# A decoder layer on 8 cores: distances from SBUF, both powers first, A's value products one unit later, the last unit head by head

## The chip, the cores and the metric

One Trainium2 chip, all 8 of its cores. Each core runs the same program on its own rows; nothing passes between cores. The metric is the device time of the slowest core in microseconds. Times inside a trace count from the first instruction of that core.

## The reference, cut to what matters

`x` is 4 x 512 x 128 in f32, the context 4 x 77 x 128. Three blocks, each on a normalized `x` and added to it:

```python
x = x + attn(_layernorm(x))      # 16 heads of 8, causal
x = x + xattn(ctx, _layernorm(x))   # one head over 77 keys
x = x + ffn(_layernorm(x))       # expert by place, not by choice

# attn: every head has a gate over the distance of query and key
R = jnp.abs(pos[:, None] - pos[None, :])
R_hat = (1.0 + jnp.exp(vv)) / (1.0 + jnp.exp(vv - wv * R))
scores = jax.nn.relu(q @ k.T) * R_hat          # per head
scores = jnp.where(causal, -jnp.inf, scores)
out = softmax(scores / sqrt(hd)) @ val @ Wo + bo

# ffn: xn = layernorm(x) * ln_scale + ln_bias
x_attn = xn @ attn_w.T + attn_b + x
h = gelu(x_attn @ w1[e] + b1[e]); eo = h @ w2[e] + b2[e]
out = gelu(eo @ next_w.T + next_b)
```

## The kernel before, in words

A sequence has four blocks of 128 rows; two cores share it. Each core finishes two blocks of queries, called A and B, and holds five blocks of rows: A, Y, Z, B, X. A's queries meet A's keys (on the diagonal), and Z's queries meet Y's keys for one of the two. B's queries meet three blocks (`BW`, 384 columns). The 16 heads go in groups of four (`HG = 4`, `G = 4`), so there are eight units (`UNITS = 8`): units 0 to 3 are A's groups, 4 to 7 are B's. A unit of A has two steps of two heads each, a unit of B has four steps of one head: 8 and 16 steps.

A step passes four engines. TensorE makes the scores of the whole unit into banks 0 to 3 (`scores(u)`, L919). VectorE multiplies them with the head's gate and takes the maximum (`gate_step`, L672 for A, L678 for B) and then subtracts it (`shift`, L688, L692). TensorE turns the block (`turn_step`, L936, and adds the closed keys, L938) into bank 4 or 5 in turn, ScalarE takes the exponential (L542, L547), TensorE multiplies with the values (`values(u)`, L965). ScalarE then copies the sums out (`o_copy`, L490), TensorE turns them (`turn_context`, L973), ScalarE saves them (`ctx_save`, L498, L501). The last unit has a form of its own, with the heads' sums made by three products each (L958).

Every engine works through its own list in the order in which it is written, and semaphores hold it until what it needs is there. So a wait holds all that is written behind it. `scores(u)` waits until all of unit u-1 is gated, `values(u)` until the unit's exponentials are made and the unit before is saved.

The start. GpSimd makes the identity and two rows of distances (L285 to L290), `minus_v` (L293) once the head columns have landed, then `first_rstd(0)` and `first_rstd(1)` (L304, L305), each a power over the variances of one half of the blocks; the latter stands behind `close_gates(0)`. VectorE norms each half (L628) when its power is there. TensorE makes 16 warm-up products of the identity (`keep_warm`, L823), then the distances into bank 5 (`distances`, L830 to L833), then it turns the normed rows (L839), projects (L848 to L864), and makes scores. ScalarE makes 16 gates of 128 x 512 by a sigmoid of these distances (L429), loads the table of the exponential (L483), and begins with the exponentials. GpSimd zeroes what lies behind the diagonal in each pair of gates (`close_gates`, L326) and masks the queries of a group (`mask_heads`, L311).

The tails. Side products for the cross attention and for the last layer are made in `context_products`, `job(0)`, `job(1)` and `job(2)` within units 1 to 4. When A's attention is whole, its tail (context, output product `attn_out`, its turned form `attn_turned`, `xscore`, softmax, `xout`, norm, `xattn`, `up`, `hidden`, `down`, `next`, `act`, `y`) runs between the units of B. B's tail comes last: L999 turns the context, L1003 to L1007 are the output products with the residual as a product of the identity, L980 is `up`, L989 `down`, L1030 to L1036 the last layer. GpSimd makes the powers of the later norms (L373, L378) and `flat` (L382).

## Time and profile before

| what | us |
|---|---|
| median of 3 runs | 78.74 (77.96 to 79.13) |
| the profiled execution | 78.9 |
| its span, slowest core (core 4) | 77.2 |
| spans of the eight cores | 75.0 to 77.2 |

Busy time on core 4 within the span:

| engine | busy us | share |
|---|---|---|
| TensorE | 61.2 | 79% |
| VectorE | 41.4 | 54% |
| ScalarE | 39.8 | 52% |
| GpSimd | 22.8 | 30% |

The page of the profile has the busy shares in 40 slices of 1.93 us, in tenths (9 is 90% or more), and under them the granted clock of TensorE, also in tenths:

```profile
PE   1999961995868796799995896879996997389960
PEld 1999751683746575674683694557986995279750
DVE  0085004538993959859619947999623423511030
ACT  1510099999992756736457174484701219503610
POOL 6042028545908400000852105005082110540000
PEclk9999999659999999999999999999996599985795
```

PE is TensorE, PEld its weight load, DVE VectorE, ACT ScalarE, POOL GpSimd. The attention's units lie in slices 9 to 29, B's tail behind them. A busy TensorE is not one at its full rate, since products overlap.

### The profile page before, as it was taken

How to read it: one execution, taken by the hardware profiler on the slowest of the kernel's cores; microseconds unless marked ns; L12 is line 12 of the kernel's file. 1: busy time of each engine (PE TensorE's matmuls, PEld its weight loads, DVE VectorE, ACT ScalarE, POOL GpSimd, SP SyncE). 2: the span in 40 equal slices, each digit the busy share in tenths (PEclk: the TensorE clock that was granted, in tenths of full speed). 3: DMA queues.
4: the chain of work that ended last, by engine and by line, in shares of the span. 5: the costliest groups of instructions: out<-in, count | busy, mean ns of one | idle time of the engine just before them, and what ended most of it. 6: DMA issues, size and time to landing. Idle time of an engine off the chain costs nothing.

```text
span 77.2 us, 1650 instructions; the slowest of 8 cores (75.0 to 77.2 us)
## 1 busy us (share of the span) xinstructions
PE 61.2 (79%) x570; PEld 50.4 (65%) x570; DVE 41.4 (54%) x186; ACT 39.8 (52%) x103; POOL 22.8 (30%) x63
## 2 busy tenths in 40 slices
PE   1999961995868796799995896879996997389960
PEld 1999751683746575674683694557986995279750
DVE  0085004538993959859619947999623423511030
ACT  1510099999992756736457174484701219503610
POOL 6042028545908400000852105005082110540000
PEclk9999999659999999999999999999996599985795
DMA  0999920000000000000000000000000000000011
GB/s 9 253 172 283 302 104 0 0 0 0 8 4 0 0 0 0 0 8 0 4 4 8 0 0 0 0 0 4 8 0 0 0 0 0 0 0 0 0 34 34
DMA packets 1450, 2.40 MB, mean 31 GB/s; under 512 B 289, under 2 KB 1058, under 8 KB 1442
## 3 DMA queue, kind: packets, MB, share of 16 engines
q1 hardware_dynamic: 1154, 2.08, 10.3%
q10 hardware_dynamic: 288, 0.22, 0.9%
q8 instruction: 4, 0.07, 0.3%
q14 instruction: 4, 0.03, 0.2%
HBM read 2.17 MB, written 0.13 MB: 30 GB/s over the span
## 4 chain that ended last, share of the span: by engine, by line
PE 52%; ACT 27%; DVE 7%; issue 5%; POOL 5%; POOLq 1%; DVEq 0%; ACTq 0%
ACT gate L429 14%; PE bank L823 9%; PE bank L936 8%; PE bank L919 5%; PE bank L965 4%; PE bank L980 4%; ACT probT L547 3%; PE bank L958 3%; ACT probT L542 3%; ACT L483 2%; DVE zbuf L678 2%; PE bank L1036 1%; POOL t_rstd L378 1%; PE bank L1025 1%; PE bank L938 1%
## 5 line engine op out<-in xcount | busy, mean ns | idle before, releaser
L936 PE MATMUL bank<-ident,zbuf 128*128 128x128 f32 x80 | 13.2, 281 | 0.4 <-DVE zbuf L692 0.2
L429 ACT ACTIVATE gate<-bank,minus_v,head_in 128x512 f32<-128x512 f32 x16 | 10.8, 812 | 5.2 <-PE bank L833 5.2
L823 PE MATMUL bank<-ident 128*128 128x128 f32 x62 | 11.1, 350 | 1.6 <-POOL ident L285 1.6
L823 PEld LDWEIGHTS bank<-ident 128*128 128x128 f32 x62 | 10.6, 263 | 1.8 <-POOL ident L285 1.6
L936 PEld LDWEIGHTS bank<-ident,zbuf 128*128 128x128 f32 x80 | 8.7, 141 | 4.0 <-DVE zbuf L692 2.4
L678 DVE CUSTOM_DVE_ANT_0 zbuf<-bank,gate,max_zb 128x384 f32<-128x384 f32 x16 | 9.1, 615 | 1.6 <-PE bank L919 1.6
L547 ACT ACTIVATE probT<-bank 128x384 f32<-128x384 f32 x16 | 7.0, 491 | 4.8 <-PE bank L936 4.6
L672 DVE CUSTOM_DVE_ANT_0 zbuf<-bank,gate 128x128 f32<-128x128 f32 x32 | 7.1, 286 | 3.5 <-PE bank L919 3.5
L919 PE MATMUL bank<-kT,q_masked 32*128 32x128 f32 (+1 forms) x96 | 7.1, 401 | 1.8 <-DVE max_az L672 1.1
L965 PE MATMUL bank<-probT,v_all 128*9 128x128 f32 x136 | 5.0, 273 | 2.6 <-ACT probT L547 1.6
L938 PE MATMUL bank<-closed,ident_low 128*128 128x128 bf16 x32 | 7.0, 219 | 0.0
L542 ACT ACTIVATE probT<-bank 128x512 f32<-128x512 f32 x8 | 4.7, 594 | 3.2 <-PE bank L938 3.1
L919 PEld LDWEIGHTS bank<-kT,q_masked 32*128 32x128 f32 x96 | 3.9, 207 | 3.4 <-issue 1.9
L692 DVE TENSOR_SCALAR zbuf<-zbuf,max_b 128x384 f32<-128x384 f32 x16 | 5.6, 416 | 0.0
L965 PEld LDWEIGHTS bank<-probT,v_all 128*9 128x9 f32 x136 | 3.1, 90 | 3.7 <-issue 3.6
L326 POOL TENSOR_SCALAR_AFFINE_SELECT gate<-gate 128x256 f32<-128x256 f32 x8 | 3.3, 407 | 7.5 <-ACT gate L429 7.5
L688 DVE SCALAR_TENSOR_TENSOR zbuf<-zbuf,max_az 128x512 f32<-128x512 f32 x8 | 5.1, 685 | 0.0
L394 POOL TENSOR_SCALAR weight_b<-weight_b,head_in 128x4 f32<-128x4 f32 x4 | 1.3, 328 | 11.8 <-ACT weight_b L557 11.8
L628 DVE TENSOR_SCALAR norm<-res,mv,rstd 128x128 f32<-128x128 f32 x5 | 1.5, 384 | 5.8 <-POOL rstd L305 5.8
L311 POOL TENSOR_SCALAR q_masked<-q_plain,row_mask 128x128 f32<-128x128 f32 (+1 forms) x7 | 3.8, 557 | 2.1 <-ACT q_plain L438 2.1
L490 ACT COPY o_sb<-bank 128x256 f32<-128x256 f32 (+1 forms) x7 | 2.3, 327 | 3.6 <-PE bank L965 3.3
L370 POOL TENSOR_SCALAR weight_z<-weight_a,head_in 128x16 f32<-128x16 f32 x1 | 0.5, 512 | 10.8 <-ACT weight_a L552 10.8
(173 smaller groups left out, 115.2 us busy)
## 6 DMA issues: line engine op xcount, KB each, us to landing
w<-in_w SPq DMA_DIRECT2D x2, 512.0 KB, 7.6
side<-in_side SPq DMA_DIRECT2D x1, 384.0 KB, 5.9
res<-in_rows SPq DMA_DIRECT2D x1, 192.0 KB, 3.2
wproj<-in_proj ACTq DMA_DIRECT2D x1, 192.0 KB, 3.5
side<-in_side SPq DMA_DIRECT2D x1, 174.0 KB, 4.9
res<-in_rows SPq DMA_DIRECT2D x1, 128.0 KB, 3.3
out_x<-y_out SPq DMA_DIRECT2D x2, 64.0 KB, 1.6
head_in<-in_heads ACTq DMA_DIRECT2D x1, 20.0 KB, 3.3
```

The source lines that it names most:

```text
L429: nc.scalar.activation(gate[:, h, :], bank[:, DIST_BANK, :], ACT.Sigmoid, bias=minus_v[:, h:h + 1], scale=w_in[:, h:h + 1]).then_inc(gate_ ...
L542: nc.scalar.activation(probT[:, u % 2, 2 * i:2 * i + 2, 0:2, :].rearrange("p h k n -> p h (k n)"), bank[:, 4 + s % 2, :].rearrange("p (h n ...
L547: nc.scalar.activation(probT[:, u % 2, hl, :, :].rearrange("p k n -> p (k n)"), bank[:, 4 + s % 2, 0:BW], ACT.Exp).then_inc(exped, 1)
L672: last = dve.tensor_tensor_reduce(z[:, at], bank[:, h % HG, role * P:(role + 1) * P], gate[:, h, role * P:(role + 1) * P], 1.0, 0.0, ALU.m ...
L678: last = dve.tensor_tensor_reduce(z[:, 0:BW], bank[:, h % HG, 0:BW], gate[:, h, P:4 * P], 1.0, max_zb[:, h:h + 1], ALU.mult, ALU.max, max_ ...
L688: dve.scalar_tensor_tensor(out=blocks, in0=blocks, scalar=0.0, in1=tops.to_broadcast([P, 4, P]), op0=ALU.max, op1=ALU.subtract).then_inc(s ...
L692: dve.tensor_scalar(z[:, 0:BW], z[:, 0:BW], 0.0, max_b[:, h:h + 1], ALU.max, ALU.subtract).then_inc(shifted, 1)
L823: mm(bank[:, b, 0:P], ident[:, :], ident[:, :], start=True, stop=True)
L919: last = mm(bank[:, i, at:at + n], q_masked[quarter(i), u % G, Q_COLS[q]:Q_COLS[q] + P], kT[quarter(i), K_COLS[key]:K_COLS[key] + n], star ...
L936: last = turn(at, zbuf[:, s % ZS, k * P:(k + 1) * P], ident[:, :])
L938: last = mm(at, ident_low[:, :], closed[:, :], start=False, stop=True, skip_group_check=True)
L965: last = mm(bank[32 * i:32 * i + VW, O_BANK, at:at + P], v_all[:, role, (u % G) * HG + i, :], probT[:, u % 2, i, k, :], start=alone or n == 0,
```

## The change

- The distances stay in SBUF. GpSimd makes the fourth block of them by one operation from the second; `distances()` and its bank are gone. ScalarE's gates read `dist`.
- `first_rstd(1)` stands ahead of `close_gates(0)`; `mask_heads(0, 1)` and `closed_keys()` change places.
- The late queries get a bank of their own (5), are projected in `project(0)`, and are copied by VectorE instead of ScalarE.
- `values(u)` of A's units stands one unit later on TensorE; ScalarE's list is written out to match. The two exponentials of a unit of A stand together.
- Side products are made in one piece in unit 4; the four products of `w2` and `next_w` go from unit 4 to B's tail, into bank 2.
- A's tail stands at other places between B's units; `xprob` and `xprob_turn` come behind unit 6's exponentials and values. In unit 6 all four turns stand together.
- In the last unit VectorE gates and shifts head by head, the four turned blocks have four banks, and TensorE makes each head's values as soon as its exponential is made.
- In B's tail the residual products stand ahead of the turned context, `xscore` ahead of `up(0)`, all of `down` ahead of `fnorm_turn`, `next(0)` ahead of `xattn`. `flat` of B goes to VectorE, A's last addition to GpSimd, A's last activation ahead of B's `hidden`.
- Warm-up products: 12, 2, 2, 1, 2 instead of 16, 4, 2, 5, 4.

```diff
+    def turn_bank(s):
+        return LAST_TURNS[s - STEPS + HG] if s >= STEPS - HG else 4 + s % 2
+
+
+    TURN_BANK, K_BANK, Q_BANK, Q_LATE_BANK, V_BANK = (6, 7), 3, 4, 5, (6, 7)
     START_BANK = 0
+
+    LAST_TURNS = (4, 5, 0, 1)
...
 
-    B_TAIL_BANK = {"context_turn": 0, "attn_out": 1, "attn_turned": 2, "xscore": 3, "xprob_turn": 0, "xout": 2,
-                   "fnorm_turn": 3, "xattn": 0, "next": 0}
+    B_TAIL_BANK = {"context_turn": 3, "attn_out": 0, "attn_turned": 1, "xscore": 4, "xprob_turn": 5, "xout": 3,
+                   "fnorm_turn": 4, "xattn": 5, "next": 4}
     A_ATTN_COLS = {"attn_out": 0, "attn_turned": P}
-
-    UP_AT = ([(5, c * P) for c in range(4)], [(1 + c, 0) for c in range(4)])
-
-    WARM = {"start": 16, "turn": 4, "masked": 2, "xscore": 5, "xout": 4}
+    WEIGHT_BANK = 2
+
+    UP_AT = ([(O_BANK, c * P) for c in range(4)], [(c, 0) for c in range(4)])
+
+    WARM = {"start": 12, "turn": 2, "masked": 2, "xscore": 1, "xout": 2}
...
-            pool.tensor_scalar(minus_v[:, :], v_in, -1.0, 1.0, ALU.mult, ALU.mult).then_inc(v_negated, 1)
+            pool.tensor_scalar(minus_v[:, :], v_in, -1.0, 1.0, ALU.mult, ALU.mult).then_inc(dist_ready, 1)
+            pool.wait_ge(near_made, 1)
+            pool.tensor_scalar(dist[:, 3 * P:4 * P], dist[:, P:2 * P], far_off, 1.0, ALU.add, ALU.mult).then_inc(dist_ready, 1)
...
             first_rstd(0)
+            first_rstd(1)
             close_gates(0)
-            first_rstd(1)
             close_gates(1)
-            closed_keys()
             close_gates(2)
             close_gates(3)
+            mask_heads(0, 1)
+            closed_keys()
             close_gates(4)
-            mask_heads(0, 1)
             close_gates(5)
             mask_heads(0, 2)
             close_gates(6)
...
+                elif name == "y":
+                    pool.wait_ge(done["act"][t], 1)
+                    pool.tensor_tensor(y_out[:, t, :], act_out[:, t, :], res2[:, t, :], ALU.add
+                                       ).then_inc(done[name][t], 1)
...
+            differ(0)
             stage("merge_early", 0)
-            differ(0)
             stage("merge_late", 0)
             scale(0)
             differ(1)
             scale(1)
+            differ(2)
             stage("attn_rstd", 0)
-            differ(2)
             scale(2)
             differ(3)
             scale(3)
             for name in ("xout_rstd", "flat"):
                 stage(name, 0)
-            for name in ("attn_rstd", "xout_rstd", "flat"):
+            for name in ("attn_rstd", "xout_rstd"):
                 stage(name, 1)
+            stage("y", 0)
...
-            act.wait_ge(v_negated, 1)
-            act.wait_ge(dist_ready, 1)
+            act.wait_ge(dist_ready, 3)
             for h in range(H):
-                nc.scalar.activation(gate[:, h, :], bank[:, DIST_BANK, :], ACT.Sigmoid, bias=minus_v[:, h:h + 1],
+                nc.scalar.activation(gate[:, h, :], dist[:, :], ACT.Sigmoid, bias=minus_v[:, h:h + 1],
...
+            weights_of_b(1)
+            o_copy(G + 1)
+
+            ctx_save(G + 1)
+            exponentials(G + 2)
+            weights_of_b(2)
+            stage("xprob", 0)
+            o_copy(G + 2)
+            stage("xprob_copy", 0)
+
+            ctx_save(G + 2)
+            exponentials(G + 3, 0)
+            exponential(STEPS - 2)
+            weights_of_b(3)
+            exponential(STEPS - 1)
+
...
+            stage("act", 0)
             stage("hidden", 1)
...
+                dve.wait_ge(q_psum, 2)
+                dve.tensor_copy(q_plain[:, 2 * P:3 * P], bank[:, Q_LATE_BANK, 0:P]).then_inc(q_late, 1)
...
-            for u in range(UNITS):
-                for k, s in enumerate(steps_of(u)):
+            for u in range(UNITS - 1):
+                for s in steps_of(u):
                     gate_step(s)
-                    if u == G + 1 and k == 0:
-                        stage("context", 0)
-                    elif u == G + 2 and k == 1:
-                        stage("attn_stats", 0)
-                if u == G + 2:
-                    stage("xmax", 0)
+                if u == G + 1:
+                    stage("context", 0)
+                elif u == G + 2:
+                    stage("attn_stats", 0)
                 for s in steps_of(u):
                     shift(s)
                 if u == G - 1:
                     zmax()
                     a_differ()
+                elif u == G + 2:
+                    stage("xmax", 0)
+
+            for s in steps_of(UNITS - 1):
+                gate_step(s)
+                shift(s)
             stage("xout_stats", 0)
             context_of_b(0)
...
-            for name in ("context_copy", "attn_stats", "xmax", "xprob_copy", "xout_stats", "fnorm", "fnorm_copy",
-                         "xattn_copy"):
+            for name in ("context_copy", "attn_stats", "xmax", "xprob_copy", "xout_stats", "fnorm", "flat", "fnorm_copy",
+                         "xattn_copy", "y"):
...
+            def weight_products():
+
+                pe.wait_ge(ld_w2, 16)
+                for c in range(FC):
+                    at = FF + c * P
+                    last = mm(bank[:, WEIGHT_BANK, c * P:(c + 1) * P], w2[:, at:at + P], mat["nwT"], start=True, stop=True)
+                last.then_inc(weight_psum, 1)
...
-                    pe.wait_ge(gate_open, H)
-                else:
+                    pe.wait_ge(q_late, 1)
+                elif s < STEPS - 2:
                     pe.wait_ge(exped, s - 1)
...
+            def last_values(i):
+
+                if i == 0:
+                    pe.wait_ge(ctx_saved, UNITS - 1)
+                pe.wait_ge(exped, STEPS - HG + i + 1)
+                at = bank[:, O_BANK, 2 * P + 32 * i:2 * P + 32 * i + VW]
+                products = ((3, 1), (0, 2), (2, 0))
+                for n, (role, k) in enumerate(products):
+                    last = mm(at, probT[:, (UNITS - 1) % 2, i, k, :], v_all[:, role, H - HG + i, :],
+                              start=n == 0, stop=n == len(products) - 1)
+                if i == HG - 1:
+                    last.then_inc(pv_done, 1)
...
+            def residual(name, t):
+
+                pe.wait_ge(biased, t + 1)
+                left, right = (ident, res_bo[:, t, :]) if name == "attn_out" else (res_bo[:, t, :], ident)
+                mm(tail_bank(name, t)[:, 0:P], left[:, :], right[:, :], start=True, stop=False)
...
                 elif name == "attn_out":
-                    pe.wait_ge(biased, t + 1)
                     pe.wait_ge(done["context_copy"][t], 1)
-                    mm(b[:, 0:D], cnormT[:, t, :], mat["wo"], start=True, stop=False)
-                    last = mm(b[:, 0:D], ident[:, :], res_bo[:, t, :], start=False, stop=True)
+                    if t == 0:
+                        residual(name, t)
+                    last = mm(b[:, 0:D], cnormT[:, t, :], mat["wo"], start=False, stop=True)
                 elif name == "attn_turned":
-                    mm(b[:, 0:P], mat["wo"], cnormT[:, t, :], start=True, stop=False)
-                    last = mm(b[:, 0:P], res_bo[:, t, :], ident[:, :], start=False, stop=True)
+                    if t == 0:
+                        residual(name, t)
+                    last = mm(b[:, 0:P], mat["wo"], cnormT[:, t, :], start=False, stop=True)
...
+            def turns(u, half=None):
+                for s in steps_of(u) if half is None else halves_of(u)[half]:
+                    turn_step(s)
+
...
+
+            scores(1)
+            turns(0)
+            project(2)
+
+            scores(2)
+            turns(1)
+            values(0)
+
+            scores(3)
+            turn_context(0)
+            turns(2)
+            values(1)
+
+            scores(4)
+            turn_context(1)
+            turns(3)
+            values(2)
+            context_products()
+
+            scores(G + 1)
+            turn_context(2)
+            values(3)
+            turns(G, 0)
+            turn_context(3)
+            side_products()
+            turns(G, 1)
+            values(G)
+
+            scores(G + 2)
+            turn_context(G)
+            stage("context_turn", 0)
+            turns(G + 1, 0)
+            stage("attn_out", 0)
+            stage("attn_turned", 0)
+            turns(G + 1, 1)
+            stage("xscore", 0)
+            values(G + 1)
+
+            scores(G + 3)
+            turn_context(G + 1)
+            turns(G + 2)
+            values(G + 2)
+            stage("xprob_turn", 0)
+
+            turn_context(G + 2)
+            stage("xout", 0)
+            turn_step(STEPS - 4)
+            turn_step(STEPS - 3)
+            last_values(0)
+            turn_step(STEPS - 2)
+            last_values(1)
+            turn_step(STEPS - 1)
+            last_values(2)
+            last_values(3)
+
             stage("fnorm_turn", 0)
+            weight_products()
+            residual("attn_out", 1)
+            residual("attn_turned", 1)
             stage("context_turn", 1)
             stage("xattn", 0)
             stage("attn_out", 1)
             stage("attn_turned", 1)
+            stage("xscore", 1)
             up(0)
-            stage("xscore", 1)
-            keep_warm(O_BANK, WARM["xscore"])
+            keep_warm(B_TAIL_BANK["xprob_turn"], WARM["xscore"])
             stage("xprob_turn", 1)
             stage("xout", 1)
-            keep_warm(O_BANK, WARM["xout"])
+            keep_warm(B_TAIL_BANK["fnorm_turn"], WARM["xout"])
+            down(range(FC))
             stage("fnorm_turn", 1)
-            down((0, 1))
+            stage("next", 0)
             stage("xattn", 1)
-            down((2, 3))
             up(1)
-            stage("next", 0)
             stage("next", 1)
 
```

The order at three places. First GpSimd at the start, before: `gate` is a pair of gates being closed, `rstd` the power's two steps, `closed` and `ident_low` the closed keys.

```order
L293 TENSOR_SCALAR minus_v<-head_in 128x16
L304 TENSOR_SCALAR rstd<-mv 128x3
L305 TENSOR_TENSOR rstd<-rstd,mhalf 128x3
L326 AFFINE_SELECT gate<-gate 128x2x128
L304 TENSOR_SCALAR rstd<-mv 128x2
L305 TENSOR_TENSOR rstd<-rstd,mhalf 128x2
L326 AFFINE_SELECT gate<-gate 128x2x128
L316 MEMSET closed 128x128
L317 AFFINE_SELECT closed<-closed 128x128
L320 TENSOR_SCALAR ident_low<-ident 128x128
L326 AFFINE_SELECT gate<-gate 128x2x128 x3
```

And now:

```order
L298 TENSOR_SCALAR minus_v<-head_in 128x16
L300 TENSOR_SCALAR dist<-dist,head_in 128x128
L311 TENSOR_SCALAR rstd<-mv 128x3
L312 TENSOR_TENSOR rstd<-rstd,mhalf 128x3
L311 TENSOR_SCALAR rstd<-mv 128x2
L312 TENSOR_TENSOR rstd<-rstd,mhalf 128x2
L333 AFFINE_SELECT gate<-gate 128x2x128 x4
L318 TENSOR_SCALAR q_masked<-q_plain,row_mask 128x256
L323 MEMSET closed 128x128
L324 AFFINE_SELECT closed<-closed 128x128
L327 TENSOR_SCALAR ident_low<-ident 128x128
```

The new block of `dist` comes in, the second half's power moves ahead of all gates, and the closed keys go behind the first masked queries.

TensorE behind the turns of unit 0, from `project(2)` (`normT` and `wproj`) on; `q_masked` and `kT` are scores, `zbuf` is turned, `probT` and `v_all` are the values, before:

```order
L864 MATMUL bank<-wproj,normT 128x128 x2
L858 MATMUL bank<-normT,wproj 128x256
L965 MATMUL bank<-probT,v_all 9x128 x8
L919 MATMUL bank<-kT,q_masked 128x128 x8
L936 MATMUL bank<-ident,zbuf 128x128 x2
L938 MATMUL bank<-closed,ident_low 128x128
L936 MATMUL bank<-ident,zbuf 128x128 x2
L938 MATMUL bank<-closed,ident_low 128x128
L973 MATMUL bank<-ident,o_sb 128x128 x2
```

And now:

```order
L878 MATMUL bank<-wproj,normT 128x128 x2
L872 MATMUL bank<-normT,wproj 128x256
L927 MATMUL bank<-kT,q_masked 128x128 x8
L944 MATMUL bank<-ident,zbuf 128x128 x2
L946 MATMUL bank<-closed,ident_low 128x128
L944 MATMUL bank<-ident,zbuf 128x128 x2
L946 MATMUL bank<-closed,ident_low 128x128
L944 MATMUL bank<-ident,zbuf 128x128 x2
L946 MATMUL bank<-closed,ident_low 128x128
L944 MATMUL bank<-ident,zbuf 128x128 x2
L946 MATMUL bank<-closed,ident_low 128x128
L963 MATMUL bank<-probT,v_all 9x128 x8
```

The values of unit 0 (L965, now L963) stood ahead of `scores(2)`; now `scores(2)` (L927) comes straight behind the projection, and the values behind all turns of unit 1.

TensorE in B's tail from the turned context (`cnorm`; `flat` and `fnormT` are `xattn` of A), before:

```order
L999 MATMUL bank<-ident,cnorm 128x128
L1025 MATMUL bank<-ident,flat 128x128
L1027 MATMUL bank<-fnormT,awT_s 128x128
L1003 MATMUL bank<-side,cnormT 128x128
L1004 MATMUL bank<-res_bo,ident 128x128
L1006 MATMUL bank<-cnormT,side 128x128
L1007 MATMUL bank<-ident,res_bo 128x128
L980 MATMUL bank<-xat,w 128x128 x4
L1010 MATMUL bank<-xkey,attnT 128x77
L823 MATMUL bank<-ident 128x128 x5
L1013 MATMUL bank<-ident,xprob 77x128
L1016 MATMUL bank<-xval,xprobT 128x128
```

And now:

```order
L911 MATMUL bank<-side,w 128x128 x4
L1009 MATMUL bank<-res_bo,ident 128x128
L1009 MATMUL bank<-ident,res_bo 128x128
L1016 MATMUL bank<-ident,cnorm 128x128
L1043 MATMUL bank<-ident,flat 128x128
L1045 MATMUL bank<-fnormT,awT_s 128x128
L1021 MATMUL bank<-side,cnormT 128x128
L1025 MATMUL bank<-cnormT,side 128x128
L1028 MATMUL bank<-xkey,attnT 128x77
L991 MATMUL bank<-xat,w 128x128 x4
L849 MATMUL bank<-ident 128x128
L1031 MATMUL bank<-ident,xprob 77x128
```

The products of `side` with `w` and those of `res_bo` come ahead of the turned context, `xkey` times `attnT` ahead of `xat` times `w`, and of five warm-up products one is left.

## Rows read from the trace of the kernel before

**Rows 1.** Cores: span in us and mean granted TensorE clock of core 1 and core 4.

```profile
core 1: 75.7 us, clock 0.952
...
core 4: 77.2 us, clock 0.924
```

**Rows 2.** Timeline of ScalarE at the start: start us, us, instruction, idle before it.

```profile
9.54 10.82 ACT L429 ACTIVATE gate<-bank,minus_v,head_in 128x512 f32<-128x512 f32 x16 [5.19 <-PE bank L833]
20.38 1.28 ACT L483 ACT_TABLE_LOAD   x1
```

**Rows 3.** Timeline of TensorE's products up to 24 us, same columns.

```profile
1.58 6.58 PE L823 MATMUL bank<-ident 128*128 128x128 f32 x32 [1.58 <-POOL ident L285]
...
13.30 0.44 PE L839 MATMUL bank<-ident,norm 128*128 128x128 f32 x2 [2.50 <-DVE norm L628]
13.86 0.89 PE L848 MATMUL bank<-normT,wproj 128*128 128x256 f32 x2
...
23.50 0.62 PE L965 MATMUL bank<-probT,v_all 128*9 128x128 f32 x16 [0.95 <-ACT q_plain L438]
```

**Rows 4.** Timeline of GpSimd up to 26 us, same columns.

```profile
4.21 0.21 POOL L293 TENSOR_SCALAR minus_v<-head_in 128x16 f32<-128x16 f32 x1 [2.18 <-DMA head_in<-in_heads]
...
5.37 0.88 POOL L305 TENSOR_TENSOR rstd<-rstd,mhalf 128x3 f32<-128x3 f32 x1
...
11.84 0.71 POOL L305 TENSOR_TENSOR rstd<-rstd,mhalf 128x2 f32<-128x2 f32 x1
...
25.67 0.37 POOL L349 TENSOR_SCALAR awT_s<-side 128x128 f32<-128x128 f32 x1
```

**Rows 5.** Timeline of VectorE, at the start and at the end, same columns.

```profile
12.58 0.67 DVE L628 TENSOR_SCALAR norm<-res,mv,rstd 128x128 f32<-128x128 f32 x2 [5.44 <-POOL rstd L305]
...
17.70 0.29 DVE L672 CUSTOM_DVE_ANT_0 zbuf<-bank,gate 128x128 f32<-128x128 f32 x1 [1.30 <-PE bank L919]
...
74.91 0.29 DVE L789 TENSOR_TENSOR y_out<-act_out,res 128x128 f32<-128x128 f32 x1 [1.21 <-ACT act_out L531]
```

**Rows 6.** Windows of core 4: from:to, length, busy us (xcount) by engine, PEclk, DMA.

```profile
13.86:17.56 3.70, 3.70 (x25) 2.96 (x25) 1.58 (x4) 3.70 (x7) 1.67 (x5) 0.54 0.00 0
17.70:33.66 15.96, 12.24 (x168) 9.52 (x169) 12.54 (x76) 11.45 (x30) 5.71 (x12) 1.00 0.01 3
36.67:42.56 5.89, 4.85 (x63) 3.64 (x59) 3.41 (x13) 3.42 (x11) 3.06 (x10) 1.00 0.02 6
```

**Rows 7.** Chain that ended last, attention: start us, us, what.

```profile
34.98 0.23 PE bank L883 x2
...
36.19 0.55 PE bank L965 x16
...
42.64 0.93 PE bank L919 x8
...
55.07 2.60 PE bank L958 x24
```

**Rows 8.** The same chain in B's tail and at the end.

```profile
58.20 0.20 DVE cnorm L720
...
60.28 0.43 PE bank L1004 x2
...
61.56 1.14 PE bank L980 x8
...
62.99 0.31 DVE xlogit L757
...
69.65 0.85 PE bank L989 x4
...
72.23 0.42 PE bank L1030 x2
```

**Rows 9.** Groups by line and form: shapes, count, busy us, mean ns, idle before.

```profile
L460 ACT ACTIVATE wq_mid<-side,wq_sum 128x128 f32<-128x128 f32 x1 | 0.4, 401 | 0.0
...
L527 ACT ACTIVATE eoT<-bank,side 128x128 f32<-128x128 f32 x1 | 0.4, 367 | 4.0 <-PE bank L989 4.0
```

228 lines of the change are left out of this document (76 added, 152 removed).

## The prediction

> **What bounds the kernel now.** I read the cores first: core 4 spans 77.2 us, a quiet core such as core 1 75.7 us [rows 1]; the profiled execution took 78.9 us, so 1.7 us lie outside the span, and it stands 0.2% above the median of 78.74. All sums below are made against 78.9 and core 4.
>
> Then the start, engine by engine. ScalarE stands idle for 5.19 us and begins its 16 gates at 9.54; what ends that wait is the last distance product on TensorE [rows 2]. TensorE makes it late because 16 warm-up products stand ahead of it, busy from 1.58 for 6.58 us [rows 3]. GpSimd had `minus_v` under way at 4.21, with the head columns [rows 4]. So the gates wait for a queue, not for data. GpSimd's second power starts only at 11.84, behind the closing of gates 0 and 1 [rows 4]; VectorE therefore norms the second half at 12.58 after 5.44 us of waiting, and gates its first scores at 17.70 [rows 5].
>
> Then the windows: from 17.70 (first gating) to 33.66 (first gating for B) VectorE is busy 12.54 of 15.96 us, TensorE 12.24, ScalarE 11.45 [rows 6]. No engine is full. The 3.4 us that VectorE stands still are waits for scores, which TensorE holds back since `values(u)` waits ahead of `scores(u+2)` for the exponentials just made; at 23.50 it waited 0.95 us for ScalarE's `q_plain` copy [rows 3]. B's units are alike, with A's tail between them. Last comes B's tail, one serial chain: `cnorm` at 58.20, `xlogit` at 62.99, end about 75.2 [rows 8, 5].
>
> **The change part by part.** *Start.* Distances leave TensorE; GpSimd adds one 128x128 operation, nearest row 0.37 us [rows 4]. The gates can start at 4.21+0.21+0.37, about 4.9 instead of 9.54. Sixteen took 10.82 us from PSUM [rows 2]. From SBUF no row shows them. The nearest pair is an Identity with a bias column at 128x128: 401 ns from SBUF, 367 from PSUM [rows 9]. Bounds: 0 to +0.034 us each, 0 to +0.5 us in all; I take +0.3. Gates end near 16.0, the table load of 1.28 [rows 2] at 17.3, the first exponential starts at 17.4.
>
> The two powers now run back to back: 5.37 to 6.25, then a small step of about 0.2 as `minus_v` takes and 0.71, end 7.2 [rows 4]. VectorE norms half 0 as before, half 1 at 7.3 for 0.67 [rows 5], and only then copies the first turned rows, to 8.5. From the first projection to the first gating it was 13.86 to 17.70, 3.84 us, at a mean granted clock of 0.54 [rows 3, 5, 6], nearly all of it the 1.2 GHz level. `project(0)` now starts at 8.6 and has one product more, 0.43 at that clock (as L1004, [rows 8]), so first gating is at 12.9. Were TensorE at 2.4 GHz throughout, about 1.5 earlier. I take 12.9: **-4.8** against 17.70. Unit 0 needs four gates, open and closed by about 8.2. VectorE's added copy of `q_late` hides behind `scores(0)`.
>
> Here a rule speaks against the change. The row first: after TensorE had stood idle for 2.50 us ahead of 13.30, its granted clock was 0.54 from 13.86 to 17.56 [rows 3, 6]. The Trainium skill, TensorE: Matmul & The Clock Gate, What's actually happening, says "the default state is throttled, and activity releases the throttle"; the row agrees. By that rule the cut in warm-up products, from 16+4 to 12+2 at the start and from 5+4 to 1+2 in the tail, buys more time at 1.2 GHz: with one more stretch like this one 72.3 us, against 70.5 by the rows alone.
>
> *A's units.* `values(u-1)` now stands where `values(u)` stood, so `scores(u+1)` is never behind a fresh exponential. Per unit TensorE has 3.06 us of work, side products included, against VectorE's 3.13, the maxima after the last unit included (12.24 and 12.54 over four, [rows 6]); ScalarE has less. Scores now come while VectorE shifts. The cover is thin, but the 3.4 us of idle shrink to 0.2: **-3.2**. Exponential 0 at 17.4 is needed by `turns(1)` near 18.4, so the gates' end keeps 1 us of cover; cover gone, each us costs up to one. First B gating: 33.66-8.0 = 25.7.
>
> *Unit 4.* Now TensorE leads. From `scores(5)` to `scores(6)` it was busy 4.85 us [rows 6]. Now the four weight products leave (about 1.0, `up(0)`'s four take 1.14, [rows 8]), and `values(3)` 0.55, a turned context 0.2 and all seven side products come in (four took 34.98 to 36.19, 1.21, so seven 2.1, [rows 7]): 6.7 of work, and 1.4 of waits for ScalarE (its save of the context 0.3, two exponentials with both hand-overs 1.1). `scores(5)` starts when unit 4 is gated, 2.2 after 25.7, at 27.9; `scores(6)` 8.1 later at 36.0; it was 42.64 [rows 7]. That is -6.6 where -8.0 stood: **+1.4** is given back.
>
> *Units 5 to 7.* Unit 5 keeps its content. In unit 6 the four turns stand together, two PSUM banks for four, so ScalarE's exponential comes between; `values(6)`, the probabilities' turn, a wait of 0.6 for `o_copy` and `xout` then stand before the last unit's first turn, though VectorE has long shifted it. Head by head, the last values (2.60 in all, 55.07 to 57.67, [rows 7]) overlap exponentials. From `scores(6)` to the last value it was 15.0; the waits added (0.5 between unit 6's turns, 0.6, and 0.9 for turns no longer spread under others' waits) less 1.0 for the overlap make it 16.0: **+1.0**. Attention ends 5.6 us earlier, near 52.1.
>
> *B's tail.* `xscore` leaves its place behind `up(0)`, 1.14, less the 0.4 it must wait for its operand: -0.75. The two residual products, 0.43 each at 1.2 GHz [rows 8], leave the chain: -0.85. Ahead of the turned context now stand the weight products and the residuals, which at 2.4 GHz end 0.6 us after `cnorm` is there: +0.6. **-1.0**.
>
> *End.* `next(0)`, 0.83 for two products, leaves the place between `up(1)` and `next(1)`; `down` 0.85 leaves the place before `up(1)` [rows 8], of which core 4 felt nearly all. `flat` on VectorE 0.35 instead of 0.79. Against it `next(0)` now stands before `xattn` and waits for `down_copy`: +0.5. **-1.4**. Core 4's mean clock is 0.924 where core 1 has 0.952 [rows 1], by a second stretch at 1.2 GHz here; I let a part of it go: **-0.4**. Output DMA of A starts earlier, hidden.
>
> Sum: 78.9-4.8-3.2+1.4+1.0-1.0-1.4-0.4 = **70.5 us**. That is the slowest core's time, as 78.9 is.
>
> **The rivals.** *TensorE becomes the bound (15%).* TensorE is nearly idle from about 13.3 to 14.6, and its load stays light until 18, so a fall to 1.2 GHz as the one behind the idle 2.50 us [rows 3, 6] can come there. Half the clock can cost half of a stretch, so up to 1.8 us of one like those 3.7. Two more of them in the attention: 73 to 74.2. Against it: the clock was 1.00 from 17.70 to 33.66 with TensorE at 77% [rows 6].
>
> *Hand-overs in the late units (10%).* Each of the last four heads passes TensorE, ScalarE, TensorE; if nothing overlaps, 4x1.4 replaces 2.6+1.6, and the side products stand before turns. Together +2: 72.5 to 73.5.
>
> *More is kept (12%).* If the first projection runs at 2.4 GHz (11.4 instead of 12.9) and unit 4 gives back half: 70.5-1.5-0.7 = 68.3, and 67.5 if the tail loses a low stretch too.
>
> *It doesn't do what it says (3%).* The gates start early but something holds the exponentials near 21.8, such as the gates at 0.97 us each from SBUF instead of 0.676 (4.9+16x0.97+1.4); then -4.8 is lost and 75.3 is left, and since the freed order then also waits for ScalarE, most of the -3.2 too: 77.3 to 78.5.
>
> *Slower than before (2%).* TensorE stays at 1.2 GHz through the attention, since after `scores(0)` nothing dense follows. It works 12.24 of 15.96 us in A's units [rows 6]; at half the clock twice that, 8.5 us more than there is time for, and B's units as much again. It decides from about 9 us of TensorE's work at 1.2 GHz, where the 8.4 us are gone, and gives 81 or more from 11; both halves give 95. Against it: the clock held through A's units at 77% busy.
>
> **How the numbers follow.** Forecast, 68.8 to 72.2: 58%. The rivals: 12, 15, 10, 3 and 2%. The range reaches down to 68.0 and up to 74.0, which leaves out half of the 12%, a third of the 15% and the last two: 16%. About 2% is what a measurement of this kernel can tell from no change. Faster by more: 95%; within it: 3%; slower: 2%.
>
> **What would show each step.** First gate at about 4.9, each still near 0.81 us, the last ending at 16. Second power done by 7.3; first gating by 12.9; the next units 3.0 us apart; first B gating near 25.7; a TensorE-led stretch at 28 to 36 with VectorE idle for 3 to 4 us; last value near 52; `cnorm` to `xlogit` 3.8 us instead of 4.8; `xlogit` to the end 9.6 us instead of 12.2. Wrong if the granted clock shows stretches of 0.5 within the attention, if gates last over 0.9 us, or if the last unit's heads stand more than 1.2 us apart.

## The result, and the profile after

| | before | after |
|---|---|---|
| median, us | 78.94 (77.96 to 79.31, 4 runs) | 69.95 (69.52 to 70.51, 4 runs) |
| profiled execution | 78.9 | 69.56 |
| its slowest core | 77.2 (core 4) | 67.8 (core 7) |
| its quickest core | 75.0 | 65.7 |

The ratio is 0.884, with a 95% interval of 0.868 to 0.900; it goes by the executions in which no die lagged behind the other, the medians by all. The forecast was 70.5. The kernel is faster by what was forecast, but that the number fits so well is in part luck: terms of the sum missed on both sides and cancelled, and one thing that decides the time had a term of only 0.4 us: how long TensorE's granted clock stays up on the slowest of eight cores.

The cores of one execution differ, because most of them lose the high clock for some us, at places of their own, which change from run to run. So from here every kernel is read twice: by its quickest core, which shows the order of the work at about the highest clock that any core had (0.95 in the kernel before, 0.99 here), and by its slowest, which sets the time.

Three of its cores (span in us, mean granted clock), against [rows 1]:

```profile
core 0: 65.7 us, clock 0.994
...
core 4: 67.8 us, clock 0.970
...
core 7: 67.8 us, clock 0.969
```

Busy shares and granted clock in 40 slices of 1.7 us, from the page of core 7:

```profile
PE   0998399299499996899699798698999976876940
...
DVE  0056977999999989990909868987222155552010
...
PEclk9999999999999999999999999999975799999997
```

VectorE is now nearly full from slice 8 to 18, where it had holes. The clock is up until slice 29 and falls at 50 us, behind most of the last values. This stretch is an old one. In the kernel before, every core had the low clock twice ahead of its last addition, for some us between 12 and 18 and again between 56 and 63.5, around the last values; core 4 had it a third time from 68.5 to 72.5. Here no core has it more than once there: cores 2, 4 and 7 from 50 us on, core 5 from 18.5, core 6 from 8, and cores 0, 1 and 3 not at all.

The start, on core 7 (start us, us, instruction, idle before it): GpSimd, then ScalarE, then TensorE.

```profile
4.36 0.37 POOL L300 TENSOR_SCALAR dist<-dist,head_in 128x128 f32<-128x128 f32 x1
...
6.59 0.73 POOL L312 TENSOR_TENSOR rstd<-rstd,mhalf 128x2 f32<-128x2 f32 x1
```

```profile
4.77 11.39 ACT L440 ACTIVATE gate<-dist,minus_v,head_in 128x512 f32<-128x512 f32 x16 [0.45 <-POOL dist L300]
16.18 1.28 ACT L483 ACT_TABLE_LOAD   x1
...
17.58 1.05 ACT L542 ACTIVATE probT<-bank 128x512 f32<-128x512 f32 x2
```

```profile
7.81 0.55 PE L854 MATMUL bank<-ident,norm 128*128 128x128 f32 x3 [1.35 <-DVE norm L646]
...
9.11 0.67 PE L863 MATMUL bank<-normT,wproj 128*128 128x256 f32 x2
...
10.82 0.73 PE L927 MATMUL bank<-kT,q_masked 32*128 32x128 f32 x16
```

The gates start at 4.77 instead of 9.54 [rows 2] and end at 16.16 instead of 20.36. The second power is done at 7.32; it was 12.55 [rows 4]. VectorE's units, its first gating of unit 0, of B's first unit and of unit 6, and the last heads' `cnorm` (same columns):

```profile
11.61 0.29 DVE L692 CUSTOM_DVE_ANT_0 zbuf<-bank,gate 128x128 f32<-128x128 f32 x1 [0.40 <-PE bank L927]
...
24.67 0.61 DVE L698 CUSTOM_DVE_ANT_0 zbuf<-bank,gate,max_zb 128x384 f32<-128x384 f32 x1
...
35.74 0.62 DVE L698 CUSTOM_DVE_ANT_0 zbuf<-bank,gate,max_zb 128x384 f32<-128x384 f32 x1 [1.68 <-PE bank L927]
...
51.17 0.19 DVE L740 TENSOR_TENSOR cnorm<-ctx_m,ctx_rec 128x32 f32<-128x32 f32 x1
```

First gating is at 11.61 instead of 17.70 [rows 5], B's first at 24.67 instead of 33.66 [rows 6]. From `scores(5)` on, TensorE leads: VectorE waits 1.68 us for `scores(6)`, where the forecast had it idle for 3 to 4. Windows of core 7, columns as in [rows 6]:

```profile
11.60:24.70 13.10, 10.75 (x146) 8.28 (x147) 12.90 (x77) 12.07 (x27) 8.63 (x17) 1.00 0.01 2
50.00:52.00 2.00, 2.00 (x12) 2.00 (x11) 0.76 (x4) 0.27 (x1) 1.12 (x2) 0.51 0.00 0
52.00:54.00 2.00, 2.00 (x12) 1.89 (x11) 0.29 (x1) 0.59 (x1) 0.00 (x0) 0.64 0.00 0
```

From the first gating to B's, 13.1 us, VectorE works 12.90 (12.54 of 15.96 before, [rows 6]). The two windows at 50 us are the start of B's tail, at the low clock. Core 6 lost the high clock at the start instead (same columns):

```profile
7.00:8.00 1.00, 0.00 (x0) 0.00 (x0) 1.00 (x4) 1.00 (x3) 1.00 (x3) 1.00 0.93 253
...
10.00:11.00 1.00, 1.00 (x4) 0.82 (x4) 0.42 (x1) 1.00 (x3) 0.41 (x1) 0.50 0.49 201
```

Its TensorE had stood idle for 2.03 us ahead of its first turned rows, on the other seven cores for 1.41 at most. Its first gating is at 13.19 and B's first at 25.73. The chain that ended last, on core 7 in B's tail (start us, us, what), against [rows 8]:

```profile
50.62 0.30 PE bank L1037
50.92 1.71 PE bank L911 x8
52.63 0.85 PE bank L1009 x4
53.49 0.15 PE bank L1016
...
55.93 0.31 DVE xlogit L777
...
65.55 0.29 DVE y_out L813
```

The weight products (L911) and the two residuals (L1009) take 2.56 us at 1.2 GHz, ahead of the turned context (L1016), for which `cnorm` was ready at 51.36 (51.17 and 0.19).

### The profile page after: what moved, and what is told of

Read it like the earlier page. It is cut to its first block, busy times and chain, and to the rows that moved or that the text cites. A ratio compares the mean times of both kernels' runs of the same rounds, so it can differ in the third digit from the quotient of the medians.

```text
span 67.8 us, 1583 instructions; the slowest of 8 cores (65.7 to 67.8 us)
## 1 busy us (share of the span) xinstructions
PE 54.3 (80%) x540; PEld 43.6 (64%) x540; DVE 42.5 (63%) x187; ACT 40.2 (59%) x102; POOL 24.7 (36%) x64
## 4 chain that ended last, share of the span: by engine, by line
PE 49%; ACT 28%; DVE 8%; DMA 5%; issue 4%; POOL 2%; DVEq 0%
ACT gate L440 17%; PE bank L944 9%; PE bank L963 6%; PE bank L927 6%; ACT probT L547 5%; DMA head_in<-in_heads 5%; PE bank L976 4%; PE bank L984 3%; DVE zbuf L698 3%; PE bank L911 3%; PE bank L1009 2%; ACT L483 2%; PE bank L946 2%; PE bank L991 2%; PE bank L1055 2%
## 5 line engine op out<-in xcount | busy, mean ns | idle before, releaser
L944 PE MATMUL bank<-ident,zbuf 128*128 128x128 f32 x80 | 12.9, 279 | 1.1 <-ACT probT L542 0.8
L440 ACT ACTIVATE gate<-dist,minus_v,head_in 128x512 f32<-128x512 f32 x16 | 11.4, 800 | 0.4 <-POOL dist L300 0.4
L849 PE MATMUL bank<-ident 128*128 128x128 f32 x38 | 7.1, 350 | 1.6 <-POOL ident L290 1.6
L927 PE MATMUL bank<-kT,q_masked 32*128 32x128 f32 (+1 forms) x96 | 6.6, 373 | 2.1 <-DVE max_az L692 1.3
L849 PEld LDWEIGHTS bank<-ident 128*128 128x128 f32 x38 | 6.6, 263 | 1.6 <-POOL ident L290 1.6
L963 PE MATMUL bank<-probT,v_all 128*9 128x128 f32 x136 | 5.0, 273 | 2.1 <-ACT probT L547 1.8
L927 PEld LDWEIGHTS bank<-kT,q_masked 32*128 32x128 f32 x96 | 3.5, 184 | 3.8 <-issue 3.7
L708 DVE SCALAR_TENSOR_TENSOR zbuf<-zbuf,max_az 128x512 f32<-128x512 f32 x8 | 5.7, 748 | 0.0
L963 PEld LDWEIGHTS bank<-probT,v_all 128*9 128x9 f32 x136 | 3.1, 90 | 3.4 <-issue 2.8
L318 POOL TENSOR_SCALAR q_masked<-q_plain,row_mask 128x128 f32<-128x128 f32 (+1 forms) x7 | 4.8, 694 | 0.3 <-DVE q_plain L669 0.3
L976 PEld LDWEIGHTS bank<-v_all,probT 128*128 128x128 f32 x24 | 3.2, 201 | 0.6 <-issue 0.5
L976 PE MATMUL bank<-v_all,probT 128*128 128x9 f32 x24 | 3.3, 259 | 0.3 <-ACT probT L547 0.3
```

What stands on the lines that cost most here:

```text
L440: nc.scalar.activation(gate[:, h, :], dist[:, :], ACT.Sigmoid, bias=minus_v[:, h:h + 1], scale=w_in[:, h:h + 1]).then_inc(gate_open, 1)
L708: dve.scalar_tensor_tensor(out=blocks, in0=blocks, scalar=0.0, in1=tops.to_broadcast([P, 4, P]), op0=ALU.max, op1=ALU.subtract).then_inc(s ...
L849: mm(bank[:, b, 0:P], ident[:, :], ident[:, :], start=True, stop=True)
L927: last = mm(bank[:, i, at:at + n], q_masked[quarter(i), u % G, Q_COLS[q]:Q_COLS[q] + P], kT[quarter(i), K_COLS[key]:K_COLS[key] + n], star ...
L944: last = turn(at, zbuf[:, s % ZS, k * P:(k + 1) * P], ident[:, :])
L963: last = mm(bank[32 * i:32 * i + VW, O_BANK, at:at + P], v_all[:, role, (u % G) * HG + i, :], probT[:, u % 2, i, k, :], start=alone or n == 0,
```

## The experiments

All times are medians over all executions. The kernel before had 79.04 to 79.20 in the calls of these runs. Spans are those of the quickest and of the slowest core of each execution, medians over the executions.

| variant | us | range | quickest | slowest |
|---|---|---|---|---|
| before | 79.04 | 77.67 to 79.21 | 75.0 | 77.3 |
| only the power first | 80.73 | 80.43 to 80.84 | 75.5 | 79.0 |
| only distances in SBUF | 77.21 | 75.39 to 77.98 | 71.5 | 75.5 |
| only these two (the start) | 77.26 | 75.69 to 78.34 | 71.7 | 75.6 |
| PSUM, 6 warm-ups ahead | 78.78 | 76.11 to 78.90 | 71.9 | 77.1 |
| **the change** | 69.95 | 69.52 to 70.51 | 65.7 | 67.8 |
| change, second power late | 70.50 | 70.03 to 72.49 | 66.0 | 68.8 |
| change, old warm-ups | 69.98 | 69.55 to 71.36 | 66.1 | 68.3 |
| change, old order of units 0 to 3 | 74.94 | 73.98 to 77.87 | 69.2 | 73.2 |
| change, values in their own unit | 82.94 | 81.60 to 83.36 | 74.5 | 81.3 |
| change, A's last pieces as before | 72.19 | 71.67 to 73.91 | 67.6 | 70.5 |
| change, weight products late | 71.97 | 70.66 to 72.16 | 65.6 | 70.2 |
| change, weight products amid the last unit | 69.10 | 68.54 to 69.45 | 66.0 | 67.4 |
| the same, four heads together | 73.66 | 73.01 to 75.11 | 65.9 | 72.0 |

### The start alone

```diff
-            close_gates(0)      # GpSimd, the kernel before
             first_rstd(1)
+            close_gates(0)
```

> The kernel before with one edit: GpSimd does the second power of 1/rms for core 0's block ahead of the wait that closes the gates, the distances stay in PSUM. Theory (the gates' late end sets the start; both parts are needed together): the second rstd is done near 7.3 us instead of 11.84 and gating could start near 13, but the gates still end at 20.4 with the exponential's table behind them, so the exponentials that the units wait for come no earlier: 0 to -0.6 us, 78.4. Rival (the late power alone holds the start): the first gating comes 4 to 5 us earlier and most of that stays at the end, about 75 us.

```diff
-                nc.scalar.activation(gate[:, h, :], bank[:, DIST_BANK, :], ...
+                nc.scalar.activation(gate[:, h, :], dist[:, :], ...
...
-            distances()         # TensorE
```

> The kernel before with one edit: the distances for the gates are made by GpSimd in SBUF (the third block too) and not by TensorE in PSUM; the 16 warm-ups and the order of the powers stay. Theory: gates start near 4.9 us and end near 16, and since the wait that closes the gates is then met earlier, the second power, behind it on GpSimd, is late by only about 1 us: -4.0 to -4.8 us, 74.3. Rival (a source in SBUF makes the gates slower on ScalarE, by over 0.5 us in all, and the power stays late): -3 us or less, 75.9.

Both edits together:

> The kernel before with both edits of the start and nothing else of the change. My forecast's term for the start: -4.8 us, 74.1. The trace of the changed kernel says more: first gating 11.6 instead of 17.7, -6.1 us there, so if nothing behind gives it back, 72.8. Rival (the units downstream wait for the gates' end, 16 us, through the exponentials): the gain stops at what the gates gained, -4.2 us, 74.7. The granted clock between 7 and 13 us should be over 0.9 if the earlier work itself is what kept it up, and near 0.54 for a stretch if the 16 warm-ups or the distances had to do with it.

The power alone made it slower: 80.73, ratio 1.031 (1.017 to 1.045). On core 6 the first gating does come at 12.0, but the exponentials still wait for the gates, and TensorE stands idle meanwhile. Its windows on core 6:

```profile
10.00:16.00 6.00, 2.65 (x29) 2.10 (x27) 4.58 (x22) 6.00 (x10) 3.46 (x9) 0.91 0.07 28
16.00:24.00 8.00, 7.28 (x62) 5.35 (x66) 3.19 (x18) 6.28 (x12) 4.49 (x11) 0.50 0.01 3
```

Busy 2.65 of 6 us, then 8 us at 0.50; all eight cores have such a stretch, between 14.5 and 25.5 us. B's first gating is at 33.69, where core 4 of the kernel before had 33.66 [rows 6]: what the earlier start had won is gone. The further loss is at the other end. The granted clock of core 6 in 40 slices of 1.97 us:

```profile
PEclk9999999755556999999999999999995699965555
```

From 69.5 us to the end the clock is 0.50, and from `xlogit` to the end of the last addition it is 13.7 us instead of 12.2 [rows 8, 5]. The edit touches nothing there; why that stretch is longer isn't shown. Both theories missed the sign.

Distances in SBUF alone give what both edits give (77.21 and 77.26; quickest cores 71.5 and 71.7): with the gates early, GpSimd's wait ends early too, and the second power starts at 6.99 (core 6 of that run) instead of 6.40 (core 2 with both edits). The pair won 3.3 us on the quickest core and only 1.8 in the time. What is lost between the two is seen in the same execution, core 5 and then core 2:

```profile
66.00:75.00 9.00, 6.63 (x26) 5.44 (x24) 0.85 (x3) 2.40 (x7) 0.00 (x0) 0.50 0.05 15
```

```profile
66.00:75.00 9.00, 3.17 (x22) 2.49 (x20) 0.59 (x2) 1.71 (x7) 0.00 (x0) 0.85 0.05 15
```

From 66 us to its end core 5 has a clock of 0.50 and is busy 6.63 us where core 2 needs 3.17 and ends 3.5 us earlier. My forecast's -4.8 for this part was thus too much in this kernel by 3.0 us. The granted clock between 7 and 13 us was 1.00 on all eight cores here, with 16 warm-ups, and on seven of the eight in the changed kernel, with 12.

```diff
-            keep_warm(START_BANK, WARM["start"])   # 16
+            keep_warm(START_BANK, 6)
             distances()
+            keep_warm(START_BANK, WARM["start"] - 10)
```

> The kernel before with one edit: the distances stay TensorE's products in PSUM, but stand behind 6 warm-ups instead of 16, with 6 more behind them. It separates the place of the distances in TensorE's row from the buffer that holds them. Theory (place is what counts): gates start near 6 us instead of 9.5, and end near 16.9, with mean spacing 0.676 us: -3.0 to -3.8 us, 75.5. Rival (the source buffer or the engine that makes the distances matters itself): less than 1.5 us comes out, 77.5 or more.

By the time, 78.78, the rival has it. The trace speaks for the theory in the part up to B. ScalarE's row on core 4 (by line and form):

```profile
L429 ACT ACTIVATE gate<-bank,minus_v,head_in 128x512 f32<-128x512 f32 x16 | 10.8, 813 | 2.7 <-PE bank L833 2.7
```

The gates start at 6.64 and end at 17.45, which is 2.9 us earlier than in the kernel before, and B's first gating, at 30.75, is earlier by 2.9 too. With the distances in SBUF alone, core 6 has the gates' end at 15.88 and B's first gating at 29.17, both 3.4 us earlier than this core had them before (19.31 and 32.61). So up to there the gain follows the gates' end, whichever buffer they read; what SBUF gives is an earlier start, although sixteen gates take 11.39 us from it against 10.81. The time itself hides this, since in three of the five executions some core had a mean clock of 0.90. The edit also leaves 12 warm-ups instead of 16, so it doesn't vary the place alone.

### The units of A

```diff
             turns(1)            # TensorE, the changed kernel
-            values(0)
+            turn_context(0)
+            values(1)
             scores(3)
```

> The changed kernel with A's value products back in their own unit, so values(u) waits for the exponentials of unit u ahead of scores(u+2). My forecast's term was -3.2 us for moving them, so +3.2 here, 73.1, with VectorE idle for scores about 3.4 us between the first gating and B's first. Rival (with ScalarE's gates done at 16 the exponentials are early, and the order matters only in units 0 and 1): +0.5 to +1.0 us, 70.7.

82.94, slower than the kernel before. The edit made more than the old order: `o_copy(u-1)` on ScalarE stands behind the exponentials of unit u in the new order, and so each unit becomes a ring. The chain of core 2:

```profile
22.75 0.60 ACT probT L542
23.35 0.27 ACT o_sb L490
...
23.66 0.70 PE bank L984 x2
...
24.39 0.23 ACT ctx_az L498
...
24.66 1.04 PE bank L963 x16
25.70 1.17 PE bank L927 x16
```

Exponential, copy, turn, save, values, scores: nothing overlaps. And the waits brought the clock down:

```profile
22.00:44.00 22.00, 17.42 (x129) 10.82 (x128) 10.27 (x45) 7.39 (x24) 1.94 (x5) 0.50 0.00 1
```

22 us at 0.50, on two cores. So the run is no price for the value products alone; the next one is.

```diff
-            turn_context(1)     # TensorE, unit 2 as an example
-            turns(2)
-            values(1)
+            turns(2, 0)
+            turn_context(1)
+            turns(2, 1)
+            values(2)
...
-            exponentials(2)     # ScalarE, likewise
-            o_copy(1)
+            exponentials(2, 0)
+            ctx_save(1)
+            exponentials(2, 1)
+            o_copy(2)
```

> The changed kernel with units 0 to 3 in the old order on TensorE and on ScalarE together: values(u) in its own unit behind its turns, the context of unit u-1 turned between the two halves of the turns, its save and the copy of the sums back in their old places on ScalarE. The run that moved the values alone gave 82.9 us, but there each unit also waited for the chain copy, turn, save in the new order. Theory 1 (my forecast's term, VectorE's waits for scores come back): quiet cores +3.2, from 65.7 to about 69, the time near 73. Theory 2 (with the start's work done early, the waits also bring the low clock into A's units, as in the run with the values alone, where five cores had 0.50 for 5 to 20 us): the slowest core 5 us or more behind the quiet ones, 76 or more.

74.94, so the order of units 0 to 3 is worth 5.0 us of time (4.5 between the lowest times) and 3.5 on the quickest core, between the two theories. VectorE's waits for A's scores (us in total, times, longest), core 0 of the kernel with the start's edits alone, and core 5 of this one, both at the full clock in these units:

```profile
DVE zbuf L674 <- PE bank L921: 5.0, 3, 3.5
```

```profile
DVE zbuf L695 <- PE bank L930: 4.5, 3, 3.4
```

The longest wait, for `scores(2)` behind `values(0)`, which waits for the first exponentials (17.58 in the changed kernel): 3.5 and 3.4 us. In the changed kernel the same line waits 0.4 in all. B's first gating is at 28.5 on this core and at 24.7 on core 7 of the changed kernel. Six of the other seven cores fell to 0.50 for some us between 18.5 and 33.5 us, which is theory 2's part: the slowest is about 4.0 behind the quickest.

### Second power, warm-ups, A's last pieces

```diff
-            first_rstd(1)       # GpSimd, the changed kernel
             close_gates(0)
+            first_rstd(1)
```

> The changed kernel with the second power behind the closing of gates 0 again. Theory 1 (the second half of the first scores stands on the path): power 2 starts at about 8.4 instead of 6.6 us, first gating 13 instead of 11.6, the units are held by VectorE from there on, so most of it stays: 70.7 to 71.4. Theory 2 (the exponentials, not before 17.6, set the pace of A's units whatever the first gating): 0 to +0.3 us, 70.1, with shorter waits of VectorE in units 2 and 3.

70.50, quickest core +0.3: little, since the gates' wait ends early anyway. Theory 2, but two of five executions had a core at 0.90 of the clock.

> The changed kernel with the numbers of warm-up products of the kernel before (16 at the start, 4, 5 and 4 later, instead of 12, 2, 1 and 2). Theory (the cut does nothing for the clock; each warm-up only holds TensorE where the rows' data is late anyway): first gating +0.3 to +0.8 us, end 0 to +0.8 us, 70.4. Rival, by the rule that speaks against the cut (The Trainium skill, TensorE: Matmul & The Clock Gate: a throttled default state that activity releases): fewer half-clock stretches on the slowest cores, 69 or less.

69.98 against 69.95: 12 warm-ups more do nothing for the time. Nor does the first gating come later: it is at 10.8 to 11.7 us on the eight cores, against 10.7 to 12.0 on seven of the changed kernel. What they do is shorten the idle time ahead of the first turned rows, to 0.79 us at most, and no core of the profiled execution has the low clock at the start. In the changed kernel's, one core in eight fell there, and it wasn't the slowest (67.3 us); whether more of them would have kept its clock isn't shown.

```diff
-            down(range(FC))     # TensorE, B's end
             stage("fnorm_turn", 1)
-            stage("next", 0)
+            down((0, 1))
             stage("xattn", 1)
+            down((2, 3))
             up(1)
+            stage("next", 0)
             stage("next", 1)
```

> The changed kernel with A's last pieces put back where they stood in the kernel before: on TensorE fnorm_turn, down 0 and 1, xattn, down 2 and 3, up, next(0), next(1) for B's end, and on ScalarE act(0) behind hidden(1). Theory 1 (each piece costs its own work on the chain, and no more): next(0)'s two products and half of down return to B's chain, +1.3 us, 71.3. Theory 2 (down, next(0) in the idle time ahead of xattn also hold TensorE's clock up; in the kernel with only the start's edits the slow cores ran from 66 us to their end at a granted clock of 0.50, up(1) taking 1.77 us instead of 1.13): on some cores the last 5 to 7 us fall to the low level, the slowest core loses 2.5 to 4 us, 72.5 to 74, and the time varies by 1 us and more from run to run. If the clock stays at 1.00 there, theory 1.

72.19, between the theories: 1.9 us on the quickest core and 2.7 on the slowest. Even the quickest lost clock there (0.975 in most executions). In one execution two cores kept 1.000 and spanned 66.5 and 66.6; the changed kernel's cores at 1.000 span 65.6 to 65.9. So at the full clock the order of these pieces is worth about 0.8 us, and the rest is the clock. The 1.4 of the forecast holds `flat` on VectorE too, which this run leaves there. Core 6, then core 2:

```profile
59.00:70.00 11.00, 8.69 (x35) 7.50 (x34) 1.15 (x4) 2.40 (x7) 0.45 (x1) 0.50 0.04 12
```

```profile
59.00:70.00 11.00, 5.96 (x34) 5.29 (x33) 0.93 (x3) 2.06 (x7) 0.45 (x1) 0.83 0.04 12
```

### Where dense work stands in the last unit

```diff
-            weight_products()   # behind fnorm_turn(0)
...
-            keep_warm(B_TAIL_BANK["fnorm_turn"], WARM["xout"])
+            weight_products()
```

> The changed kernel with the four weight products taken from ahead of B's turned context and put into the idle time behind xout (in place of its 2 warm-ups), their copy on ScalarE behind hidden(0). Theory 1 (the weight products, 1.71 us at the low clock, stand on B's chain): cnorm to xlogit falls from 4.76 to about 3.1 us, 68.3. Theory 2 (TensorE's clock falls behind the last values whatever follows, and a lighter row there only moves the low stretch on): under 0.7 us is gained, 69.3 or more.

On cores with the high clock `cnorm` to `xlogit` does fall: on core 0 from 3.37 us (50.48 to 53.85) to 2.93 (51.03 to 53.96). But the time rose by 2.0 (by 1.1 between the lowest times). The slowest core now has 0.50 from 52 to 61 us (core 7 of the profiled execution; `up` took 1.79 us, 1.14 in [rows 8]). Theory 1 counted only the chain, theory 2 only a shift of the low stretch; it grew longer.

```diff
             turn_step(STEPS - 1)
+            weight_products()
             last_values(2)
             last_values(3)
             stage("fnorm_turn", 0)
-            weight_products()
```

> The changed kernel with the four weight products (128 columns each) between the last turn and the values of the last two heads, not behind fnorm_turn. Theory 1 (the low clock near 50 us on some cores follows the sparse 9-column products and TensorE's waits of the last unit; dense work among them keeps it up): quiet cores +0.3 to +0.6, 66.2, but the slowest core no more than 0.7 behind, 68.6 in all. Theory 2 (the low stretch comes whatever stands there): the slowest core stays 2 behind the quiet ones, 70.2. Theory 3 (as in the run with them behind xout, the tail is left too light without them): the slowest core has 0.50 for 5 us and more in the tail, 71.5.

Nearer theory 1 than theory 2: the quickest core pays 0.3, and the slowest is 1.4 behind it (by the medians), where theory 1 had 0.7 and theory 2 had 2. Quickest and slowest core of the profiled execution:

```profile
core 4: 66.0 us, clock 0.991
core 5: 66.8 us, clock 1.000
```

No core of it has the low clock ahead of its last addition, where the changed kernel had it on three cores at 50 us. 69.10, ratio to the kernel before 0.881 (0.866 to 0.896). Its four executions all lie below the lowest of the changed kernel's (two more of those took 69.48 and 69.54), so it looks better by 0.4 to 0.9 us; but the two were not timed against each other, and the intervals of their ratios overlap, so this is likely and not shown.

```diff
-            last_values(0)
             turn_step(STEPS - 2)
-            last_values(1)
             turn_step(STEPS - 1)
             weight_products()
+            last_values(0)
+            last_values(1)
             last_values(2)
```

> The version with the weight products ahead of the last two heads' values (69.1 us), with one further edit: the last unit's four turns stand together, then the weight products, then the values of all four heads. My forecast held that head by head the last values overlap exponentials and save 1.0 us. Theory 1 (that overlap is real): without it +0.5 to +1.0, 69.6 to 70.1. Theory 2 (four turns of 0.4 us and 0.9 us of weight products cover ScalarE's four exponentials of 0.5 us, so no wait is left and TensorE's work sets the end of attention either way): quiet cores' spans fall by up to 0.5 us, from 66.0 to 66.5 to about 65.7, 68.7 in all, if the clock stays at 1.00 in the tail; the last 24 products, all of 9 columns, then stand in one stretch of 2.6 us, and if they bring the low clock back, the slowest core is over 1.5 us behind the quiet ones, 70 or more.

Theory 2 with its last clause: the quickest core is no slower (65.9 against 66.0), so head by head overlaps nothing that counts; but the time is 73.66, with the slowest core about 6 behind. Windows of core 6 and of core 7 of one execution:

```profile
45.00:50.90 5.90, 5.79 (x53) 5.60 (x53) 2.79 (x13) 2.27 (x8) 2.54 (x6) 1.00 0.02 4
...
60.00:70.00 10.00, 8.29 (x32) 6.65 (x30) 1.63 (x5) 2.39 (x7) 1.09 (x3) 0.50 0.02 7
```

```profile
45.00:50.90 5.90, 5.85 (x55) 5.61 (x54) 2.64 (x14) 2.24 (x8) 2.34 (x5) 1.00 0.02 4
...
60.00:70.00 10.00, 2.63 (x18) 2.23 (x18) 0.51 (x2) 1.42 (x5) 0.22 (x1) 0.96 0.05 13
```

Until 50.90 both ran the same row at the full clock. Behind the 24 products of 9 columns, at 52.5 us, core 6 fell to 1.2 GHz, and stayed there to the end, though TensorE was busy 8.29 of the last 10 us. Core 7, with the same products, did not fall, so they make the fall likely and don't decide it.

## Why the prediction was right, and where it was not

By the traces of core 4 before and core 7 after, the sum is -9.0 us up to B's first gating, +1.0 and +1.0 to the last value, 0.0 to `xlogit`, and -2.3 to the end: -9.3, where the terms gave -8.4. The start and the end gave more than forecast, B's tail gave nothing; that these nearly cancel is luck.

- **Gates at 4.9, ending near 16**: right (4.77, 16.16). The bound of a gate's price was missed: +0.57 us in all against 0 to +0.5 [rows 9].
- **First gating at 12.9**: 11.61 on the core shown. The step that failed is "nearly all of it the 1.2 GHz level" for the stretch from the first projection on. At 2.4 GHz it took 2.50 us, not 4.3; TensorE had been idle only 1.35 us ahead of the first turned rows, where it had been idle for 2.50 ahead of the second half before [rows 3]. The forecast named this case ("about 1.5 earlier") and did not choose it. On one core of eight the forecast's case did come: core 6 was idle for 2.03 us, fell, and gated first at 13.19.
- **-4.8 for the start, -3.2 for A's units**: the split failed, the sum held. B's first gating came 9.0 us earlier, for 8.0 forecast; the extra us is the start's clock. The start alone gave 1.8 us of time, and the units' order 5.0. The 3.4 us of waits in the old order were measured with late gates and late scores alike. With early scores they are 4.5 to 5.0, because the gates' end, still 16.2, sets the first exponential. So each edit seems to remove the wait that would have eaten the other's gain.
- **+1.4 for unit 4**: +1.0 (`scores(6)` at 34.63, 8.0 earlier than in [rows 7]). **+1.0 for units 5 to 7**: the stretch took 16.0, as forecast. But its part "less 1.0 for the overlap" fell: four heads together cost the quickest core nothing.
- **-1.0 for B's tail**: 0.0 on the shown core (4.76 against 4.79 [rows 8]), both around a low stretch, and -1.4 on core 0 (3.37), at the full clock. The step that failed is "which at 2.4 GHz end 0.6 us after `cnorm` is there": on the slowest core they ran at 1.2 GHz and ended 2.1 us after.
- **-1.4 for the end and -0.4 for core 4's low stretch**: together -2.3 in the trace (9.9 us from `xlogit` against 12.2), and 2.2 by the run that undid the order. At the full clock that run gives about 0.8 for the order, so it is the second term, the clock's, that was too small: the stretch at 68.5 us is gone as a whole. The forecast's own list of signs had 9.6 us here, 0.8 less than its terms make (12.2-1.4-0.4).
- **The rival of the low clock (15%)** came on two cores of the profiled execution, 5 and 6, with one stretch each in the start or A's units, and B's first gating 1.1 us later than on core 7. They weren't the slowest, so the time doesn't show it. By the forecast's own sign ("stretches of 0.5 within the attention") this counts against it. Other orders are worse: 74.9 and 82.9 us are this rival in neighbouring kernels, the latter with the ring of waits on top, past its 73 to 74.2.

The rule that spoke against fewer warm-ups (the Trainium skill, TensorE: Matmul & The Clock Gate, What's actually happening) put the time at 72.3. Here the cut cost the time nothing: 69.98 with the old numbers. A section of the same page, HAM oscillation — how this bites in real kernels, says that TensorE falls back when it waits between bursts of products. The run with the power alone agrees: busy 2.65 of 6 us, then 0.50. The run with four heads together does not: TensorE was busy 5.79 of 5.90 us at the full clock, and the clock fell 1.6 us behind it. What the two have in common isn't settled here, and neither is why one core falls where another with the same row doesn't.

## What to carry to other kernels

Read the granted clock of every core, not only of the profiled one: a gain on the quickest core counts only if the slowest keeps its clock, and where products of few columns stand, in one stretch or with wide ones between them, can be worth more than a shorter chain (73.7 against 69.1 us for the same work). When a start is moved forward, ask which wait downstream ends at a time that doesn't move (here the gates' end), since it takes the gain back until the order behind it changes too. And an edit that looks neutral, such as one power earlier, can lose 1.7 us: its gain went into a low stretch of the clock behind the idle time that it gave TensorE, and a second one came at the end.
